# An attention and mixture-of-experts layer: work moved off VectorE, and products with the values issued for two key blocks at a time

### Which function is being tuned?

```python
x = x + attn(layernorm(x))        # attn: z + softmax(q k / sqrt(8)) v @ w_proj, z normalised once more
x = x + ffn(layernorm(x))
def ffn(x):
    h = rms(x, n1_w)
    q, k, v = rms(heads(h @ wq.T), qn_w), rms(heads(h @ wk.T), kn_w), heads(h @ wv.T)
    ao = softmax(causal(q @ k.T * 8 ** -0.5)) @ v        # then @ wo.T; features 0 to 31 set to 0
    x = x + ao
    xf = rms(x, n2_w)
    wts = top-2 of softmax(xf @ gate_w.T), renormalised
    return x + sum(wts[e] * expert_e(xf))                # features 0 to 31 set to 0
```

### What does the change do?

- `values` is one task for two steps: TensorE waits for the exponentials of both blocks of keys, and issues their 2 x 4 matmuls in a row.
- The norms 3 and 4 of `y`: ScalarE squares with a running sum and scales, in place of VectorE; GpSimd has two instructions less there.
- Splitting q and k: the cast to `part1` and the cast to `part2` go to ScalarE, the third part of q to GpSimd. In layer 0 `part1` is taken from PSUM ahead of the copy of qk; in layer 1 the squares for the head norm are taken there.
- The two head-norm weights are multiplied once into one, and only k is scaled by it.
- `down`: two token blocks per task, into a wide bank. VectorE makes one product for all four experts of both blocks; GpSimd adds the four and adds the sum to `x1`. The store waits for GpSimd. `scaled` lies in the room of `h_l2`, so an expert task of the next sequence waits for it.
- The planner's costs follow, `SWITCH` is 12 in place of 3, `AHEAD` 1.2 in place of 0.2, `FEED` 300 and 200 in place of 100 and 0, and `FIRST` has 69 entries, many of them by layer or number, in place of 19.

```diff
-AHEAD = 0.2
-FEED = {"dve": 100.0, "act": 0.0}
+AHEAD = 1.2
+FEED = {"dve": 300.0, "act": 200.0}
...
-VALUES = ((1.0,) * 4, (1.0, 0.8, 0.58, 0.38))
+VALUES = ((1.85,) * 2, (1.65, 0.81))
...
+        rank_of = {key: way[key] + FIRST.get(key[1][0], 0.0) + FIRST.get(key[1][:1] + key[1][2:3], 0.0) for key in self.parts}
...
-SWITCH = 3.0
-FIRST = {'score': 1, 'route': -202, 'parts_in_rows': 25, ...
+SWITCH = 12.0
+FIRST = {"apply": -93, "att_t": -9, "down": 60, "expert": -195, ...
...
-                    freed(sp, ("down", s, BLOCKS - 1))
+                    sp.wait_ge(down_ready, 2 * s + 2)
...
+                if name == "down":
...
+                    freed(pool, ("down", s, k))
+                    out2 = x1[s % X1][:, 2 * k:2 * k + 2, KEPT:]
+                    add(scaled[:, :, 0:2, :], scaled[:, :, 0:2, :], scaled[:, :, 2:4, :])
+                    pool.drain()
+                    add(scaled[:, :, 0, :], scaled[:, :, 0, :], scaled[:, :, 1, :])
+                    pool.drain()
+                    add(out2, out2, scaled[:, :, 0, :]).then_inc(down_ready, 1)
...
+                    nc.gpsimd.memset(rows[:, :, :, MAX_ROW:MAX_ROW + 2], 0.0)
+                    nc.gpsimd.tensor_tensor(rows[:, :, :, 4 * HD:5 * HD],
+                                            rest[:, 0, :, :].rearrange("p t (h d) -> p t h d", d=HD),
+                                            part2[:, 0, :, :].rearrange("p t (h d) -> p t h d", d=HD), ALU.subtract).then_inc(q3_ready[layer], 1)
...
+                elif name == "stats":
...
+                    for k in range(BLOCKS):
+                        ins = nc.scalar.activation(n[w - 2][:, k, :], y[s % 2][:, k, :], ACT.Square, scale=float(D) ** -0.5,
+                                                   accum_out=ms2[w][:, k:k + 1])
...
+                elif name == "apply":
...
+                    for k in range(BLOCKS):
+                        ins = nc.scalar.activation(n[w - 2][:, k, :], y[s % 2][:, k, :], ACT.Copy, scale=rstd[w][:, k:k + 1])
...
+                    if layer:
+                        nc.scalar.activation(rest[:, :, :, :], made, ACT.Square)
+                    else:
+                        nc.scalar.activation(part1[:, :, :, :], made, ACT.Copy).then_inc(f1_ready[0], 1)
+                    nc.scalar.activation(qk[:, :, :, :], made, ACT.Copy).then_inc(free, 1)
+                elif name == "part1":
+
+                    act.wait_ge(q_scaled, s + 1)
+                    nc.scalar.activation(part1[:, :, :, :], qk[:, :, :, :], ACT.Copy).then_inc(f1_ready[1], 1)
+                elif name == "part2":
...
+                    nc.scalar.activation(part2[:, :, :, :], rest[:, :, :, :], ACT.Copy).then_inc(f2_ready[layer], 1)
...
+                    nc.vector.tensor_tensor(scaled, bank[:, :, 0:EXPERTS * OUTC].rearrange("p k (e n) -> p k e n", e=EXPERTS),
+                                            wts[:, 2 * k:2 * k + 2, :].unsqueeze(3).broadcast_to([P, 2, EXPERTS, OUTC]), ALU.mult
+                                            ).then_inc(free, 1)
...
+                    for i in (last - 1, last):
+                        for half in range(2):
+                            freed(pe, ("shifted", s, layer, i, half))
+                    first = STEP_AT[s, layer, last - 1]
+                    if first % BLOCKS == 0 and first > 0:
+                        pe.wait_ge(ot_ready, first // BLOCKS)
+                    for i in (last - 1, last):
+                        g, kb = divmod(i, BLOCKS)
+                        c0, step = P * kb if layer else 0, STEP_AT[s, layer, i]
+                        for j in range(GROUP):
+                            ins = nc.tensor.matmul(pv[32 * j:32 * j + 32, c0:], v_one[SET[s, layer]][:, kb, GROUP * g + j, :],
+                                                   probs[:, step % RING, j, c0:], start=(kb == 0), stop=(kb == BLOCKS - 1),
+                                                   tile_position=(0, 32 * j))
+                        ins.then_inc(pv_done, 1)
```

### What did one profiled run look like?

How to read it: one execution, slowest core, us unless ns; L and a number is a source line. 1 busy time by engine, 2 the same in 40 slices (tenths; PEclk the granted TensorE clock), 3 DMA queues, 4 the chain that set the end, 5 groups by cost and what they waited for, 6 DMA issues and landing times.

```text
span 1174.9 us, 20203 instructions
## 1 busy us (share of the span) xinstructions
PE 1046.8 (89%) x7224; PEld 532.6 (45%) x7346; DVE 880.1 (75%) x2167; ACT 695.9 (59%) x860; POOL 214.1 (18%) x389
## 2 busy tenths in 40 slices
PE   2489869888999899989999899988999999989997
PEld 1323324433454455434554455433464435546554
DVE  2398987898789877897778877888768874687633
ACT  1247647447864766557665677545756783574644
POOL 7310221202321111220220211220110230110100
PEclk9579979989999999999999999999999999999999
DMA  3470027306070415006060233205042005050000
GB/s 87 88 136 1 10 43 116 68 1 108 2 118 1 84 34 98 21 1 108 11 118 1 46 64 67 61 1 108 1 73 47 1 11 107 1 100 19 2 1 18
DMA packets 215376, 58.15 MB, mean 49 GB/s; under 512 B 203881, under 2 KB 215278, under 8 KB 215278
## 3 DMA queue, kind: packets, MB, share of 16 engines
q1 hardware_dynamic: 215278, 56.85, 26.4%
HBM read 4.40 MB, written 2.10 MB: 6 GB/s over the span
## 4 chain that ended last, share of the span: by engine, by line
PE 67%; DVE 12%; issue 9%; ACT 7%; POOL 1%; DVEq 1%; SPq 1%; POOLq 0%; DMA 0%; another core or an unknown queue 0%; ACTq 0%
PE pv L1071 14%; PE small L1026 12%; PE wide L1053 12%; PE wide L1115 11%; DVE neg_max L859 6%; PE small L1127 4%; PE small L978 3%; ACT probs L699 3%; PE wide L1000 3%; PE small L1029 2%; PE small L1040 2%; PE wide L1056 2%; DVEq L753 1%; ACT q_t L690 1%; PE small L1010 1%
## 5 line engine op out<-in xcount | busy, mean ns | idle before, releaser
L859 DVE TENSOR_REDUCE neg_max<-small 128x1 f32<-128x512 f32 (+3 forms) x1024 | 545.5, 582 | 119.2 <-PE small L1029 64.7
L699 ACT ACTIVATE probs<-wide 128x1024 f32<-128x1024 f32 (+3 forms) x512 | 421.1, 865 | 167.7 <-PE wide L1053 70.9
L1026 PE MATMUL small<-k_t,q_t 128*128 128x512 bf16 (+3 forms) x932 | 291.1, 352 | 41.3 <-DVE neg_max L859 33.7
L1053 PE MATMUL wide<-q_t,k_t 128*128 128x512 bf16 (+3 forms) x994 | 263.6, 342 | 14.1 <-ACT probs L699 8.0
L1071 PE MATMUL pv<-probs,v_one 128*32 128x512 f32 (+3 forms) x2048 | 229.6, 525 | 3.9 <-ACT probs L699 2.6
L1026 PEld LDWEIGHTS small<-k_t,q_t 128*128 128x128 bf16 x1024 | 96.6, 99 | 250.7 <-DVE neg_max L859 97.7
L1053 PEld LDWEIGHTS wide<-q_t,k_t 128*128 128x128 bf16 x1024 | 93.0, 98 | 108.7 <-ACT probs L699 45.9
L618 POOL CAST q_tok<-neg_max 128x16 bf16<-128x16 f32 x64 | 17.6, 276 | 524.9 <-DVE neg_max L859 524.9
L1029 PE MATMUL small<-mask_qk,id_b 128*128 128x128 bf16 x512 | 106.1, 220 | 2.1 <-issue 0.2
L690 ACT ACTIVATE q_t<-small 128x1024 bf16<-128x1024 bf16 x64 | 65.4, 1023 | 66.3 <-PE small L1040 66.2
L1056 PE MATMUL wide<-mask_kq,id_b 128*128 128x128 bf16 x512 | 100.3, 220 | 0.4
(11 more groups left out here) (136 smaller groups left out, 1034.0 us busy)
## 6 DMA issues: line engine op xcount, KB each, us to landing
x<-in_L_attn_z_dram SPq DMA_DIRECT2D x8, 256.0 KB, 2.9
k_t<-k_tok SPq DMA_TRANSPOSE x128, 3.4
out_dram<-x SPq DMA_DIRECT2D x8, 256.0 KB, 2.3
q_t<-q_tok SPq DMA_TRANSPOSE x64, 3.4
room<-in_L_ffn_e_l_dram SPq DMA_DIRECT2D x2, 256.0 KB
room<-in_L_ffn_e_up_dram SPq DMA_DIRECT2D x2, 128.0 KB
room<-in_L_ffn_e_w_dram SPq DMA_DIRECT2D x2, 128.0 KB
room<-in_L_ffn_e_l_dram SPq DMA_DIRECT2D x2, 128.0 KB
```

The lines of the kernel that those rows point to most:

```text
L699: nc.scalar.activation(probs[:, step % RING, 2 * half:2 * half + 2, c0:], bank[:, :, c0:], ACT.Exp).then_inc(free, 1)
L859: ins = nc.vector.tensor_reduce(neg_max[:, SET[s, layer], qb, h:h + 1], bank[:, 0:width], AX.X, ALU.max, negate=True)
L1026: ins = nc.tensor.matmul(bank[:, 0:width], q_t[SET[s, layer]][:, h // 2, P * qb:P * (qb + 1)], k_t[SET[s, layer]][:, h % 2, h // 2, 0:widt ...
L1053: ins = nc.tensor.matmul(bank[:, k, c0:], k_t[SET[s, layer]][:, k, pair, P * kb:P * (kb + 1)], q_t[SET[s, layer]][:, pair, c0:], start=Tru ...
```

### How fast was the old version?

| | |
|---|---|
| timed runs, median (lowest to highest) | 1178.36 us (1178.34 to 1179.4), 3 runs |
| profiled execution | 1176.64 us |
| its span, first to last instruction | 1174.9 us |
| busy: TensorE, VectorE, ScalarE, GpSimd | 89%, 75%, 59%, 18% of the span |
| granted TensorE clock, mean | 0.964 of full |

### What was expected?

TensorE was taken as the bound in most periods, VectorE bounding or sharing it from 150 to 315 us. Sum: 1176.64 - 23 - 30 - 8 + 4 + 2 + 3 - 4 = 1120.6, median about 1122 us; range 1080 to 1165.

### Did it help?

The edit saved 5.1% of the run time.

The changed kernel takes 1117.76 us (median of four runs, 1116.47 to 1118.46) against 1178.35 us before: a ratio of 0.9485, with a 95% interval from 0.9469 to 0.9501. The forecast was 1122 us. The profiled execution is one of 1117.27 us, with a span of 1115.6 us.

What follows compares the result with a forecast made beforehand.

Steps and rivals of the forecast that it cites:

- step 4: ScalarE's added casts, squares and scalings, 79 us, are covered by TensorE's work: +4 us, between 0 and +30.
- step 7: All queues laid out anew with new priorities and settings: -4 us, between -8.0 and +42.
- Step 1: Values matmuls in pairs on TensorE: 111 fewer excursions into narrow column tiles at 0.22 us each, -23 us.
- Step 2: 108.5 us of work taken off VectorE shortens the score matmuls' waits for row maxima: -30 us, between -8 and -34.
- Step 3: TensorE's granted clock, lowered where it stood waiting, partly recovers, mainly from 150 to 315 us: -8 us, between 0 and -14.
- near 1.00 from 150 us on: Sign that the forecast is right: TensorE's granted clock is near 1.00 from 150 us on.
- Step 5: GpSimd takes 56 us more work, which may stop VectorE's scalings of x and z: +2 us, between 0 and +8.
- Step 6: Longer chains at the kernel's ends: +1 us in the first preparation, +2 us after the last matmuls, together +3.
- A: Rival: every wait goes and TensorE's stream alone is left, 1087 us; chance 0.15.
- B: Rival: only the pairs pay, VectorE's waits moving to ScalarE or the transposes, 1164 us as a median; chance 0.14.
- C: Rival: ScalarE's queue lengthens the preparations, six of them by 9 us each, 1213 us; chance 0.10.
- The forecast's own condition: The forecast falls above all if TensorE was never held by VectorE's load but by the order; no size given.

Runs made afterwards that it cites:

- the test's copies: Kernel after, every queue as it is, plus a drain and 16-column copy on ScalarE behind each step's first exponential, 256 times: 1141.44 us, ratio 0.9699.
- the nudged kernel: Kernel after with each of its 69 priorities moved by a fixed pattern, by at most 1, laid out anew: 1181.79 us, ratio 1.0031.

### Why the forecast held, and which step failed

The time came out 4 us below the forecast, but not by the forecast's sum. Two steps failed: ScalarE's load was priced at next to nothing (step 4), and the order was bounded too narrowly (step 7). That the sum came out so near all the same is in part luck.

**Step 1, pairs (-23): held**, but only in an order made for them. 113 excursions at the measured 0.20 us are -23. The two kernels that pair the steps in before's order, or in one laid out with before's table, lose 30 and 39 us.

**Step 2, VectorE's relief (-30): held in size**, though measured in the other direction, by adding load. VectorE's busy time fell by 97.3 us, at 0.38 us each -37; this estimate lies a little beyond the forecast's best of -34. VectorE at 782.8 us was forecast as 772; the wait for maxima was forecast as under 10 and was 11.1. The working took the gain from that wait, which is a good sign and a poor measure: of the added load's cost it showed under a third. Whether the slope was steeper at the higher load of before is open.

**Step 3, the clock (-8): agrees.** By the rows of the two stretches, 25 x 0.13 + 140 x 0.03 = 7.5 us at most. The forecast's "near 1.00 from 150 us on" held behind 175 us only; from 150 to 175 us it was 0.86. It is no term of its own beside the measured slopes, since those contain the clock that the added load costs: 0.968 on the mean with the load on VectorE, 0.975 in the kernel after.

**Step 4, ScalarE (+4, 0 to +30): mis-sized.** The load was right (765.0 us busy, forecast 775). "As load this is covered by TensorE's work" was wrong: at 0.36 us each the 69.1 us more cost about +25, an estimate, since the test's copies stand behind exponentials and not in preparations.

**Step 5, GpSimd (+2, 0 to +8): within its bounds, as far as is known.** GpSimd is busy for 41 us more, where 56 were forecast. The three scalings of x and z took 43.5 us in place of 38.4 (8.9 + 8.9 + 20.6): z rose from 339 to 443 ns and its later scaling from 339 to 513, while y fell from 702 to 586. At 0.38 the 5.1 us are +1.9. The row maxima stayed at 685 ns (682 before) with more of GpSimd beside them. That agrees with the lock of the Trainium skill ("SBUF — State Buffer", section "Who interferes with whom"), from which reductions are spared; no run here took GpSimd's work away.

**Step 6, the ends (+3): held at the end**, 2.0 us of a forecast 2. At the start, where +1 was forecast, the first score matmul comes 1.5 us later (61.22 us for 59.70), but the third is level again (63.24 for 63.28).

**Step 7, the order (-4, between -8 and +42): the step that failed, in its bounds.** The forecast's bounds are 50 us apart. The kernel after and the one with priorities moved by at most 1 do the same work and lie 64 us apart, and with before's table it is 149 us. So at least one of each two lies outside the bounds, whatever the loads are worth. The value -4 is not confirmed either. The terms measured at a fixed order, -23 - 37 + 25 + 2, with GpSimd's share within VectorE's, make -33 us. The profiled executions differ by 1176.64 - 1117.27 = 59.4. So some 26 us of the gain come from none of the priced loads. I put them down to the new order; this is not shown, as before's work was never run in an order fitted as closely. It is the remainder of a sum of slopes that were measured with load added in other places than the change took it from, and a price of VectorE of 0.65 us in the kernel before, in place of 0.38, would leave nothing of it. The mistake was to bound an unknown order by the two waits that the trace of before names. In the nudged kernel the preparations come up to 57 us later, and that stands in no row of TensorE's waits.

**The rivals.** *A* (1087 us, every wait goes) is out: waits of 11.1 and 9.1 us are left, and the pace of 126 us a sequence is TensorE's. *B* (1164, only the pairs pay) is out: the time lies 46 us below it, and load on VectorE is felt at the kernel after. *C* (1213, slower) did not come, since ten groups of transposes still wait for shifted matmuls, but by 2.6 us on average where it had been 15.5; by these rows its slack was nearly used up. Late preparations, its mechanism, are what the nudged kernel shows, and there only the order differs from the kernel after. The forecast's own condition, that it falls if TensorE was held by the order and not by VectorE's load, was put as an either-or. Load on VectorE costs time, and so does a change of the order alone.

Still open: how the gain divides between VectorE's relief and the order, whether another table would be better than this one, and what a table fitted to the pairs alone or to the relief alone would give.

### What carries over to other kernels?

When a change makes a planner lay out all queues anew, price the new order as a term of its own, with bounds as wide as what a small disturbance of its priorities does; the waits of the old trace don't bound it. To learn what a part of such a change is worth, hold the order of every queue fixed and add or take away just that load; a part tried alone in an order laid out anew measures the order. Where TensorE is busy for 97% of a period, other engines' work is still not free: here each microsecond added on VectorE or ScalarE cost nearly 0.4 us, as an estimate.

### What did the runs show of the hardware that was not expected?

A squaring on ScalarE that also sums is two instructions: after each of the 64 (303 ns) comes a read of the accumulator of 194 ns, 12.4 us in all. Scaling 128 elements by a factor per partition took 391 ns on ScalarE, where the squaring, whose factor is a constant, took 303 ns, and 309 ns on VectorE before. Row maxima over 512 elements that run back to back overlap: each takes 0.68 us, and one starts every 0.60 us. A drain ahead of each ends the overlap and costs 0.18 us.
